# The experts' bias: from a product in every slot to eight banks added to the sum

### What is the reference?

```python
def _L0_attn_ref(x, wq, bq, wkv, bkv, wo):        # B 2, t 1024, e 256; G 4 groups, 4 query heads each, D 128
    q = (x @ wq + bq).reshape(b, t, G, QPG, D).transpose(0, 2, 3, 1, 4)
    kv = (x @ wkv + bkv).reshape(b, t, G, 1, 2 * D).transpose(0, 2, 3, 1, 4)
    k, v = (kv[..., :D], kv[..., D:])
    q, k = q + pe, k + pe                          # pe: sinusoidal positions
    scores = jnp.einsum('bgqtd,bgksd->bgqts', q, k) / math.sqrt(D)
    scores = jnp.where(causal, scores, -jnp.inf)
    probs = jax.nn.softmax(scores, axis=-1)
    out = jnp.einsum('bgqts,bgksd->btgqd', probs, v).reshape(b, t, G * QPG * D)
    return out @ wo

def _L0_ffn_ref(x, gate_w, expert_w, expert_b):   # 8 experts, the best 2 of each token
    xf = x.reshape(B * S, D)
    gate_logits = xf @ gate_w.T
    top_vals, top_idx = jax.lax.top_k(gate_logits, 2)
    w = jax.nn.softmax(top_vals, axis=-1)
    y_all = jnp.einsum('td,eod->teo', xf, expert_w) + expert_b[None, :, :]
    y_sel = jnp.take_along_axis(y_all, top_idx[:, :, None], axis=1)
    return jnp.sum(y_sel * w[:, :, None], axis=1).reshape(B, S, -1)

mod = (_silu(c) @ wmod).reshape(2, 6, 1, -1)
sa, ca, ga, sb, cb, gb = (mod[:, i] for i in range(6))
ga = (2 * (ga >= 0) - 1) * jnp.maximum(jnp.abs(ga), 0.25)   # gb the same
x = x + ga * _L0_attn_ref(_layernorm(x) * (1 + ca) + sa, wq, bq, wkv, bkv, wo)
x = x + gb * _L0_ffn_ref(_layernorm(x) * (1 + cb) + sb, gate_w, expert_w, expert_b)
```

### What was edited?

The bias product goes out of every slot and every dense pair. In its place the two softmax weights of a token are laid out by expert (`coef` or, for the routed tokens, `stack_coefs` on GpSimd), split into an upper and a lower plane, and stacked as 96 columns for four tiles at a time. TensorE turns the stack, ScalarE reads it back (`coef_t`), and eight pairs of products with a table (`bias_table`, 96 rows, built by GpSimd) give the weighted bias of two tiles each in the bank `ps_m`. VectorE adds each bank to `acc`. Four of the pairs of tiles belong to sequence 0 (slots 6 to 9 on TensorE), four to sequence 1 (after dense pairs 2 to 5). `picks` is made once more by VectorE in the last frame of attention. The places of the late slots are written to another tile (`n_picked`), since GpSimd still reads the picks.

```diff
+PLANES = 3
+COLS = HALF * EXPERTS
+BIAS_PAIRS = [0, 1, 2, 3, 6, 7, 4, 5]
...
+def tile_rows():
+
+    return np.ascontiguousarray(np.tile(np.repeat(np.eye(HALF, dtype=np.float32), EXPERTS, axis=0), (PLANES, 1)))
...
             def bias_tables():
 
-                flat = bias_planes[0:FREE, :, :].rearrange("p x o -> p (x o)")
-                pool.wait_ge(t_mm, NS * (B * HEADS - 1))
-                pool.iota(bias_sign[:, :], pattern=[[0, 8]], base=0, channel_multiplier=1,
-                          allow_small_or_imprecise_dtypes=True).then_inc(bias_step, 1)
-                pool.memset(bias_ones[:, :].bitcast(F32), -1.0).then_inc(bias_set, 1)
-                pool.memset(bias_planes[:, :, :].bitcast(F32), 0.0).then_inc(bias_step, 1)
-                pool.wait_ge(bias_step, KE + 2)
-                pool.wait_ge(bias_in, 32 * KE + 16 * FREE)
-                pool.tensor_scalar(flat, bias_raw[:, :], 1.0, 1.0, ALU.mult, ALU.mult).then_inc(bias_step, 1)
-                pool.wait_ge(bias_step, KE + 3)
-                pool.tensor_scalar(flat, flat.bitcast(F32), bias_sign[:, 0:1], 1.0, ALU.mult,
+                low = slice(2 * COLS, PLANES * COLS)
+                done = KE + 6
+                pool.wait_ge(bias_in, 32 * KE + 48)
+                pool.tensor_tensor(bias_raw[:, 0, :], bias_raw[:, 1, :], mod_rows0[0:PLANES * COLS, 1, :],
                                    ALU.mult).then_inc(bias_step, 1)
-                pool.wait_ge(bias_step, KE + 4)
-                pool.tensor_tensor(flat, flat.bitcast(F32), bias_raw[:, :], ALU.subtract).then_inc(bias_set, 1)
+                pool.wait_ge(bias_step, done)
+                pool.tensor_scalar(bias_cut[:, :, :], bias_raw[:, :, :], 1.0, 1.0, ALU.mult, ALU.mult).then_inc(bias_step, 1)
+                pool.wait_ge(bias_step, done + 1)
+                pool.tensor_tensor(bias_cut[low, :, :], bias_raw[low, :, :], bias_cut[low, :, :].bitcast(F32),
+                                   ALU.subtract).then_inc(bias_step, 1)
+                pool.wait_ge(bias_step, done + 2)
+                for i in range(HALF):
+                    last = pool.tensor_scalar(bias_table[:, :, i, :], bias_cut[:, :, :].bitcast(F32), tile_row[:, i:i + 1], 1.0,
+                                              ALU.mult, ALU.mult)
+                last.then_inc(bias_set, 1)
+
+            def stack_coefs(chosen, weight, n, planes, done):
+
+                scaled = [picks[:, f, 0:n, :] for f in range(FREE)]
+                for f in range(FREE):
+                    pool.tensor_tensor(scaled[f], chosen[:, f, :, :], weight[:, f, :].unsqueeze(2).to_broadcast([P, n, EXPERTS]),
+                                       ALU.mult).then_inc(bias_step, 1)
+                pool.wait_ge(bias_step, done + 2)
+                pool.tensor_tensor(scaled[0], scaled[0], scaled[1], ALU.add).then_inc(bias_step, 1)
+                pool.wait_ge(bias_step, done + 3)
+                sums = scaled[0].rearrange("p (g i) e -> p g (i e)", i=HALF)
+                for v in (0, 2):
+                    pool.tensor_scalar(planes[:, :, v, :], sums, 1.0, 1.0, ALU.mult, ALU.mult).then_inc(bias_step, 1)
+                pool.wait_ge(bias_step, done + 4)
+                pool.tensor_tensor(planes[:, :, 1, :], sums, planes[:, :, 0, :].bitcast(F32),
+                                   ALU.subtract).then_inc(bias_set, 1)
...
+                    pool.wait_ge(t_mm, NS * (B * HEADS - 1))
+                    pool.wait_ge(r_dve, FIRST_PICKS + FREE)
+                    stack_coefs(picks, r_weight, NT, stack0, KE)
                     bias_tables()
...
+            pool.wait_ge(near["step"], 2 * HALF + 6 + HALF)
+            stack_coefs(near["pick"], near["weight"], HALF, stack1[:, 0:1, :, :], KE + 8)
             for m in range(HALF):
                 scatter_again(m)
...
                 if s == SLOTS:
                     pe.wait_ge(late["logits_set"], 1)
+                    pe.wait_ge(y_add, 4 * B * HEADS + len(BIAS_PAIRS))
...
-                nc.tensor.matmul(bank, bias_ones[:, :], bias_planes[:, bass.ds(e, 1), :].rearrange("p x o -> p (x o)"),
-                                 start=True, stop=False)
                 for k in range(KE):
                     w = [t[:, k, bass.ds(e, 1), :].rearrange("p x o -> p (x o)") for t in (we_hi, we_lo)]
                     last = held_late(bank, (slot_hi[i][:, k, :], slot_lo[i][:, k, :]), w,
-                                     False, k == KE - 1, (slot_lo_set, s + 1) if k == 0 else None)
+                                     k == 0, k == KE - 1, (slot_lo_set, s + 1) if k == 0 else None)
                 last.then_inc(slot_mm, 1)
...
+            def turn_coefs(planes, bank):
+
+                for g in range(2):
+                    last = pe.transpose(bank[0:PLANES * COLS, g * P:(g + 1) * P],
+                                        planes[:, g, :, :].rearrange("p v c -> p (v c)").bitcast(F32), ident[:, :])
+                last.then_inc(small_mm, 1)
+
+            def bias_product(o):
+
+                first = 2 * BIAS_PAIRS[o]
+                pe.wait_ge(small_read, 1 if first < NT else 3)
+                pe.wait_ge(y_add, 4 * B * HEADS + o)
+                for i in range(2):
+                    g, k = divmod((first + i) % NT, HALF)
+                    last = nc.tensor.matmul(ps_m[:, i * O:(i + 1) * O], coef_t[:, g * P:(g + 1) * P],
+                                            bias_table[:, first // NT, k, :], start=True, stop=True)
+                last.then_inc(bias_mm, 1)
...
-                nc.tensor.matmul(bank, bias_ones[:, :], bias_planes[:, pair, :].rearrange("p x o -> p (x o)"),
-                                 start=True, stop=False)
                 for k in range(KE):
                     w = [t[:, k, pair, :].rearrange("p x o -> p (x o)") for t in (we_hi, we_lo)]
-                    last = held_late(bank, (h2_hi[d % 2][:, k, :], h2_lo[d % 2][:, k, :]), w, False, k == KE - 1,
+                    last = held_late(bank, (h2_hi[d % 2][:, k, :], h2_lo[d % 2][:, k, :]), w, k == 0, k == KE - 1,
                                      (h2_lo_set, d + 1) if e2 == 0 and k == 0 else None)
                 last.then_inc(moe_mm, 1)
...
+                if s == 4:
+                    pe.wait_ge(bias_set, 2)
+                    pe.wait_ge(y_add, 4 * B * HEADS)
+                    turn_coefs(stack0, ps_m)
+                if 6 <= s < 10:
+                    bias_product(s - 6)
...
                     experts(d, e2)
+                    if d == 0 and e2 == 1:
+                        pe.wait_ge(bias_set, 3)
+                        pe.wait_ge(coef_set, 2)
+                        turn_coefs(stack1, ps_o)
+                    if 2 <= d * 4 + e2 < 6:
+                        bias_product(NT // 2 + d * 4 + e2 - 2)
...
+            def read_coefs(count, bank):
+
+                act.wait_ge(small_mm, count)
+                if count > 1:
+                    act.wait_ge(bias_mm, NT // 2)
+                keep_hi(coef_t[:, :], bank[0:PLANES * COLS, 0:2 * P]).then_inc(small_read, 1)
...
+                if s == 5:
+                    read_coefs(1, ps_m)
...
             mix_first(0)
+            read_coefs(3, ps_o)
...
+                    if b + 1 == B and l + 1 == HEADS and q == 0:
+                        dve.wait_ge(t_mm, NS * (B * HEADS - 1))
+                        for f in range(FREE):
+                            nc.vector.tensor_tensor(picks[:, f, :, :], tiles_of(iota8[:, :]),
+                                                    r_first[:, :, f:f + 1].to_broadcast([P, NT, EXPERTS]),
...
+                dve.wait_ge(coef_set, 1)
+                sums = coef[:, :, :].rearrange("p n e -> p (n e)")
+                for v in (0, 2):
+                    nc.vector.tensor_copy(stack1[:, 1, v, :], sums).then_inc(coef_step, 1)
+                dve.wait_ge(coef_step, 3)
+                nc.vector.tensor_tensor(stack1[:, 1, 1, :], sums, stack1[:, 1, 0, :].bitcast(F32),
+                                        ALU.subtract).then_inc(coef_set, 1)
+
+            def add_bias(o):
+
+                dve.wait_ge(bias_mm, o + 1)
+                pair = acc[:, 2 * BIAS_PAIRS[o]:2 * BIAS_PAIRS[o] + 2, :].rearrange("p n e -> p (n e)")
+                nc.vector.tensor_tensor(pair, ps_m[:, :], pair, ALU.add).then_inc(y_add, 1)
...
                 if 4 <= s < 8:
                     statistics(s)
+                if 7 <= s < 11:
+                    add_bias(s - 7)
...
-            mix(0, {})
+            mix(0, {}, range(2, 6))
+            add_bias(NT // 2)
+            mix(0, {}, range(6, EXPERTS))
+            add_bias(NT // 2 + 1)
             finish(0)
             hidden2_lo(2)
             mix(1, {}, range(2, 2 * DENSE_EARLY - 2))
+            add_bias(NT // 2 + 2)
             slot_lower(SLOTS)
             mix(1, {}, range(2 * DENSE_EARLY - 2, 2 * DENSE_EARLY))
+            add_bias(NT // 2 + 3)
             slot_lower(SLOTS + 1)
             for s in range(SLOTS, ALL_SLOTS):
```

(60 more changed lines are left out.)

### What did one profiled run look like?

One profiled execution on the slowest core, in us unless ns is written; L12 is line 12 of the kernel. 1 busy time (PEld: TensorE's weight loads), 2 busy tenths in 40 slices (PEclk: granted clock), 3 DMA queues, 4 the chain that ended last, 5 costly groups with the idle time before them and its releaser, 6 DMA issues.

```text
span 878.9 us, 17029 instructions
## 1 busy us (share of the span) xinstructions
PE 864.5 (98%) x5431; PEld 771.7 (88%) x5431; DVE 739.6 (84%) x1686; ACT 545.6 (62%) x1254; POOL 321.8 (37%) x392
## 2 busy tenths in 40 slices
PE   8999999999999999999999999999999999999997
PEld 8888889888888888888888989998988898889996
DVE  6878888888888888878878889888888989879677
ACT  5686666666666666664566666666666666675552
POOL 2744122222222222131534444444422222576563
PEclk9999999999999999999999999999999999999999
DMA  7000900000000000310000000000000000442485
GB/s 270 2 12 14 282 19 13 13 12 12 12 12 12 12 12 13 102 13 6 1 26 13 14 13 13 13 13 14 13 13 8 7 13 13 150 138 92 139 255 171
DMA packets 41361, 43.36 MB, mean 49 GB/s; under 512 B 7264, under 2 KB 38526, under 8 KB 41214
## 3 DMA queue, kind: packets, MB, share of 16 engines
q1 hardware_dynamic: 38936, 36.22, 13.4%
q0 software_dynamic: 2304, 6.29, 2.3%
q10 hardware_dynamic: 56, 0.02, 0.0%
HBM read 32.29 MB, written 15.21 MB: 54 GB/s over the span
## 4 chain that ended last, share of the span: by engine, by line
PE 91%; DVE 4%; DMA 1%; ACT 1%; issue 1%; POOL 1%; POOLq 0%; SPq 0%; ACTq 0%
PE ps_t L1094 14%; PE ps_s L978 8%; PE ps_s L982 8%; PE ps_s L979 8%; PE ps_o L970 7%; PE ps_o L974 7%; PE ps_o L971 7%; PE ps_m L978 4%; PE ps_m L982 4%; PE ps_m L979 4%; PE ps_m L970 3%; PE ps_m L974 3%; PE ps_m L971 3%; PE ps_o L1104 1%; PE ps_t L978 1%
## 5 line engine op out<-in xcount | busy, mean ns | idle before, releaser
L1450 ACT ACTIVATE pt_hi<-ps_t 128x512 fp32r<-128x512 f32 (+2 forms) x320 | 171.0, 534 | 121.0 <-PE ps_t L1094 120.4
L1500 ACT ACTIVATE probs<-ps_s,neg_max 128x128 f32<-128x128 f32 (+7 forms) x256 | 190.1, 743 | 80.3 <-DVE neg_max L1905 78.3
L1914 DVE TENSOR_TENSOR pt_lo<-ps_t,pt_hi 128x512 fp32r<-128x512 f32 (+2 forms) x320 | 192.6, 602 | 13.7 <-ACT pt_hi L1450 10.1
L1905 DVE TENSOR_REDUCE neg_max<-ps_s 128x1 f32<-128x128 f32 (+7 forms) x256 | 192.6, 752 | 3.7
L730 POOL TENSOR_TENSOR q_lo<-raw,q_hi 128x512 fp32r<-128x512 f32 x60 | 77.6, 1293 | 308.8 <-ACT q_hi L1450 308.8
L1094 PE MATMUL ps_t<-ident,probs 128*128 128x128 f32 x1152 | 188.6, 272 | 0.9 <-DVE pt_lo L1914 0.9
L1094 PEld LDWEIGHTS ps_t<-ident,probs 128*128 128x128 f32 x1152 | 141.9, 141 | 20.7 <-DVE pt_lo L1914 4.9
L978 PE MATMUL ps_s<-k_hi,q_hi 128*128 128x512 f32 (+2 forms) x354 | 148.6, 420 | 2.4 <-ACT probs L1500 2.4
L1952 DVE SCALAR_TENSOR_TENSOR acc<-ps_m,rsum,acc 128x256 f32<-128x256 f32 x256 | 111.4, 477 | 15.7 <-PE ps_m L982 15.1
L1899 DVE TENSOR_TENSOR ps_s<-ps_s,mask 128x128 f32<-128x128 f32 x256 | 75.7, 296 | 57.0 <-PE ps_s L982 49.4
L982 PE MATMUL ps_s<-k_hi,q_lo 128*128 128x512 f32 (+2 forms) x354 | 123.3, 348 | 0.0
(11 more groups left out here) (341 smaller groups left out, 1715.8 us busy)
## 6 DMA issues: line engine op xcount, KB each, us to landing
slot_out_dram<-y_slot SPq DMA_DIRECT2D x38, 128.0 KB, 1.9
wq_raw<-in_L_attn_wq_dram SPq DMA_DIRECT2D x32, 128.0 KB, 2.3
wo_raw<-in_L_attn_wo_dram SPq DMA_DIRECT2D x32, 128.0 KB, 2.1
wkv_raw<-in_L_attn_wkv_dram SPq DMA_DIRECT2D x2, 1024.0 KB, 6.4
acc<-in_L_attn_x_dram SPq DMA_DIRECT2D x2, 1024.0 KB, 16.9
we_raw<-in_L_ffn_expert_w_dram SPq DMA_DIRECT2D x1, 2048.0 KB, 8.5
slot_rows<-slot_rows_dram SPq DMA_DIRECT2D x2, 1024.0 KB, 7.6
slot_rows_dram<-in_L_attn_x_dram SPq DMA_DIRECT2D x1, 1920.0 KB, 16.6
```

The lines of the kernel that those rows point to most:

```text
L1450: return nc.scalar.activation(dst, src, ACT.Copy, scale=scale)
L1500: nc.scalar.activation(probs[par][:, prob_offset(i):prob_offset(i) + w], ps_s[:, i % 2, col:col + w], ACT.Exp, bias=neg_max[:, par, i:i + ...
L1905: nc.vector.tensor_reduce(neg_max[:, par, i:i + 1], ps_s[:, i % 2, col:col + w], AXIS_X, ALU.max, negate=True).then_inc(max_set, 1)
L1914: nc.vector.tensor_tensor(pt_lo[:, q % PT, lo:CH], ps_t[:, q % 2, lo:CH], pt_hi[:, q % PT, lo:CH].bitcast(F32), ALU.subtract).then_inc(pt_ ...
```

### What were the times without the change?

| What | us |
|---|---|
| Median of 3 runs | 881.38 (881.19 to 881.51) |
| The profiled execution | 880.79 |
| Its span | 878.9 |
| PE, DVE, ACT, POOL busy in the span | 864.5, 739.6, 545.6, 321.8 |

### What happened to the run time?

Change in run time: +0.74%.

The changed kernel took 888.31 us (median of 8 runs, 886.72 to 889.50), the kernel before 881.47 us beside it. The ratio is 1.0074, 95% interval 1.0063 to 1.0085: slower by 0.74%. The profiled execution took 886.74 us, with a span of 885.0 us against 878.9 us, so the trace explains 6.1 us of the 6.8 us. The executions of the changed kernel spread more than those of the kernel before: at a mean granted clock of 0.998 they took 886.7 to 886.9 us, at 0.996 to 0.992 they took 888.0 to 889.5 us; the profiled one is of the first sort.

A forecast was written before the change was run, and what follows sets the result against it. TensorE was taken to set the pace from 800 to 858 us: saving 8.1 - 2.1 - 2.3 = 3.7 us against 6.5 us of waits gave +2.8, cut to +2.0 us, so 883.4 us, between 879.2 and 886.4 us.

The forecast's parts named there:

- the direction: Whole kernel: slower; slower by over 0.2% had chance 0.42, within 0.2% 0.31, faster by over 0.2% 0.27.
- the size: Whole kernel: +2.0 us, to 883.4 us.
- The waits for the adds: TensorE's bias products share one PSUM bank and wait for VectorE's adds; with 0.2 us elsewhere, 6.5 us lost.
- three waits in the slots: Slots 7 to 9: adds stand behind the slot's lower half on VectorE; about 3 us lost.
- one in the dense part: Dense part: the seventh add follows two mixes needing the expert pair TensorE has just finished; 1.7 us lost.
- one in front of the late slots: First late slot: waits for the eighth add, again behind two mixes; 1.6 us lost.
- the saving: TensorE, slots and dense part: old bias products removed save 8.1 us, 2.1 us of it after the last slot.
- The new work: TensorE: 16 added products of 256 columns and four transposes cost about 2.3 us; 0.2 us of waits elsewhere.
- The rebate: Final sum: some waits fall into idle time already there, so +2.8 us is cut to +2.0 us.
- GpSimd's new work: GpSimd: its added work fits in its 7.9 us of waiting for the late places.
- The strongest other way: VectorE runs ahead, adds finish when TensorE asks, all but 1 us of saving stays: 878.7 us; no separate chance given.

### Why the prediction had the direction and missed the size

The main cause of the 6.8 us is the order of VectorE's work. All eight bias products share one PSUM bank and need the add of the one before. In the slots each add stands behind the lower half of a slot that TensorE can turn only after its next bias product, so that the slots run one at a time, 2.32 us each; in the dense part the last two adds stand behind two mixes each. With six of the eight adds moved ahead in that order, and nothing else, the kernel took 881.99 us instead of 888.31 us (ratios to the kernel before 1.0007 and 1.0074). With only the four of the slots moved it took 884.30 us.

The traces give the steps, in us from the start. The closing chain is what follows the last copy: store, gathers, joins.

| Kernel | TensorE through with the late slots | Last slot's result copied out from | Span |
|---|---|---|---|
| before | 859.27 | 859.47 | 878.9 |
| before, old bias products left out | 856.25 | 857.74 | 876.8 |
| changed, new products and adds left out | 857.70 | 858.54 | 877.3 |
| changed, six adds moved ahead | 860.64 | 860.84 | 880.3 |
| changed | 865.75 | 865.95 | 885.0 |

**The waits for the adds were read rightly from the program's order.** The prediction put three waits in the slots at 3 us, one in the dense part at 1.7 us and one in front of the late slots at 1.6 us, 6.3 us. The trace after shows 1.04, 0.91 and 0.56 us of idle TensorE in the slots, 1.66 us and 1.37 us in the other two, 5.5 us. Moving the adds gave back 6.3 us by the medians and 4.7 us by the spans; the agreement of the 6.3 us is luck, since 1.6 us of it is a spread of the changed kernel's runs that nothing in the prediction spoke of. The add was put at 0.68 us and took 0.681 us, the mix at 0.48 us and took 0.475 us.

The Trainium skill, "PSUM — Partial Sum Buffer", section "Engine vs sequencer instructions", says that the queues of ScalarE, VectorE and GpSimd are strictly first in, first out. The trace agrees: the add that began at 814.89 us had its bank full a microsecond earlier and sat behind the lower half of 814.47 us. The wait itself can't be dropped, as the next product would overwrite a result that has not been added. The section "PSUM bank collisions raise a hardware error" of the same page also has it that a matmul must not write a bank while another engine reads it; no run here shows such a collision.

**The step that failed is the saving.** The prediction took TensorE's busy time of 9.5 to 10.0 us in every 10 as proof that each product taken out is time won, 6.0 us of it ahead of the closing chain. With the 38 + 16 old products left out of the kernel before and nothing put in, the kernel took 878.79 us against 881.30 us: 2.5 us. In the trace TensorE is through with the late slots 3.0 us sooner, and the last copy starts 1.7 us sooner.

**The new work was put too low as well.** The prediction had 2.3 us of products and turns and 0.2 us of waits besides those for the adds. In the traces the preparation (stacks, turns, reads, tables) puts TensorE back by 1.4 us (856.25 to 857.70 us), and the products and adds in the better order by another 2.9 us (to 860.64 us), 4.4 us together. The waits make up most of the difference: in the kernel with the adds moved ahead TensorE waits 0.6 us before it can turn the first stack, 0.9 us for the experts' numbers of the late slots and 0.3 us for adds. Up to the end of the late slots the prediction thus had -6.0 + 2.5 + 6.3 = +2.8 us, and the traces have -3.0 + 4.4 + 5.1 = +6.5 us, of which the closing chain gives 0.4 us back. By the medians the steps are -2.5, +0.1, +3.1 and +6.3 us, 7.0 us together against the measured 6.8 us.

**Why the saving was small.** Two limits stood behind TensorE's work. The first is in the slots. ScalarE copies the result of a slot out of its bank only after the upper half of a later slot, so that 1.22 us pass from a turn to the next slot's first product. TensorE needed 1.07 us per slot with the bias product and 0.94 us without; between slots 24 and 36 the changed kernel came down only from 1.076 to 1.029 us per slot (first products 851.90 to 864.25 us over 12 slots, before 844.60 to 857.51 us). Copying the result out ahead of the upper half changed nothing while the bias products were there (881.28 against 881.24 us). Without them single slots took 0.94 us, but TensorE was through with the late slots only 0.1 us sooner, as loads and stores of rows held it up then. How the 3.1 us that TensorE did not gain are shared among these limits was not taken apart.

The second limit is GpSimd's gathers. ScalarE copies the last slot's result out only after it has weighted rows that GpSimd gathered for sequence 0. Without the old bias products GpSimd gave out that gather at 853.64 us, it landed 3.66 us later, ScalarE stood idle for 1.21 us, and the copy of a result that was ready at about 856.4 us began at 857.74 us. In the kernel before GpSimd gave out the same gather at 854.02 us. With the same landing time the last copy could have begun at about 858.1 us at the earliest there, an estimate, 1.4 us before it did. So even a faster TensorE would have shown little at the end. This is read from the traces and the program's order; no run moved the copy ahead of the gathered rows. Copying results out ahead of the upper halves, without the bias products, gave 0.9 us (877.87 against 878.79 us), and the last copy began 0.7 us sooner there (857.04 us), as the gathered rows landed sooner.

The Trainium skill, "Perfetto Trace Analysis", section "Identifying the Most-Contended Engine", warns that the busy share of matmuls is no good measure of how near TensorE is to its limit, and puts the arithmetic done against the peak and the busy share of weight loads in its place. The traces agree: from 799 to 830 us the matmuls of the kernel before are busy 30.32 of 31 us and those of the kernel without bias products still 29.76 us, while the weight loads fall from 29.56 to 27.99 us. But with 29.56 of 31 us the loads of the kernel before did not show either how little would come back.

**The rebate was wrong.** The prediction cut its sum from +2.8 to +2.0 us because "some of the waits falls into idle time that is there already". There was hardly any: TensorE's waits before are 0.5 and 0.2 us from 797 us on.

**GpSimd's new work** was said to fit into its waiting for the late places. It did: in the changed kernel GpSimd still waited 1.18 us for those places after the new work. The preparation as a whole is not free, though. With products and adds left out the changed kernel took 878.86 us, as much as the kernel before without its bias products (878.79 us), but only because the 1.4 us by which TensorE was later fell into ScalarE's wait for gathered rows.

**The strongest other way**, adds finished when TensorE asks and all but 1 us of the saving kept, 878.7 us, was wrong in its second half. With the adds moved ahead the first half holds nearly (0.3 us of waiting for them), and the time is 881.99 us: no faster than before.

**What stays open.** 1.6 us of the changed kernel's median lie above its profiled execution (888.31 against 886.74 us), with granted clocks down to 0.992 in the longer runs; the kernel with the adds moved ahead has no such gap (881.99 and 882.06 us), nor has the one with the four adds of the slots moved (884.30 and 884.61 us). Where in those runs the clock was lower was not seen.

### What carries over to other kernels?

Before crediting a busy engine with every instruction taken away, look for the ring that stands next: from the engine's output through the others back to the bank it needs, and compare its length with the engine's own work per round. Then look at the end of the stage for work of another engine that stands in front of the last result, like the gathered rows here, and how long before the result it is done: that bounds what the faster engine can give. When one bank carries a series of product and add, put the add in the reader's queue ahead of anything that needs a later instruction of the writer; otherwise two engines that overlapped run in turn. A wait of that sort is free to mend, since the same work in another order gave back 6.3 of the 6.8 us here.

### What did the runs show of the hardware?

A matmul of 256 columns of the split kind came every 0.117 to 0.12 us and one of 512 every 0.23 us with weights loaded anew for each, but the second of a slot starts 0.20 to 0.22 us after the first, which stands behind the turn: a slot of two turns and six products takes 0.94 us, not the 0.70 us of the six products alone. The changed kernel's runs went with granted clocks from 0.998 to 0.992 and times from 886.7 to 889.5 us, most of them at the long end; the kernel without bias products ranged as widely (878.2 to 880.9 us), but with its median near the short end, the one with the adds moved ahead from 881.3 to 883.0 us.
